# Top-k attention: the row maximum goes in with the second key product, two copies move to ScalarE, and the order of work on every engine is changed

**Profiler page.** How to read it: one execution, slowest core, us unless ns; L and a number is a source line. 1 busy time by engine, 2 the same in 40 slices (tenths; PEclk the granted TensorE clock), 3 DMA queues, 4 the chain that set the end, 5 groups by cost and what they waited for, 6 DMA issues and landing times. The chain is left out here.

```text
span 5037.6 us, 82707 instructions
## 1 busy us (share of the span) xinstructions
PE 4485.7 (89%) x24852; PEld 3424.1 (68%) x24852; DVE 3849.6 (76%) x7326; ACT 2933.5 (58%) x3142; POOL 1321.0 (26%) x3069
## 2 busy tenths in 40 slices
PE   8996799999979999999779799997999779998997
PEld 7883566666656666666556566665666569998997
DVE  5555899989989989999888899888999453334545
ACT  2222777777767777777667677776777224542002
POOL 0001343434323433333223243332343130000000
PEclk9996899999989999999999899999999989999998
DMA  5441101101111010111101010110100272225334
GB/s 176 157 144 45 28 25 41 44 23 43 29 34 40 28 39 27 43 40 29 35 22 40 23 43 20 47 39 21 43 26 19 81 225 85 104 106 180 94 95 169
DMA packets 259871, 321.70 MB, mean 64 GB/s; under 512 B 107216, under 2 KB 244784, under 8 KB 255216
## 3 DMA queue, kind: packets, MB, share of 16 engines
q1 hardware_dynamic: 247568, 286.83, 19.8%
q0 software_dynamic: 4832, 19.40, 1.2%
q10 hardware_dynamic: 6912, 9.44, 0.5%
HBM read 202.04 MB, written 113.54 MB: 63 GB/s over the span
## 5 line engine op out<-in xcount | busy, mean ns | idle before, releaser
L803 ACT ACTIVATE marks<-scores,now 128x2304 fp8e5<-128x2304 f32 x864 | 1909.6, 2210 | 58.8 <-DVE scores L840 41.1
L758 PE MATMUL ps_o<-probs,vals 128*65 128x384 f32 x3456 | 1254.6, 486 | 0.2 <-ACT probs L810 0.2
L810 ACT ACTIVATE probs<-ps_t 128x768 f32<-128x768 f32 x864 | 696.3, 806 | 926.9 <-PE ps_t L748 926.3
L728 PE MATMUL ps_s<-keys,q_rows 128*128 128x384 f32 x3456 | 855.7, 384 | 259.8 <-DVE scores L840 223.4
L743 PE MATMUL ps_t<-q_cols,keys 128*128 128x384 f32 x3456 | 1009.2, 373 | 0.0
L728 PEld LDWEIGHTS ps_s<-keys,q_rows 128*128 128x128 f32 x3456 | 628.4, 195 | 476.4 <-DVE scores L840 293.6
L840 DVE TENSOR_SCALAR_CACHE_REDUCE scores<-ps_s 128x1152 f32<-128x1152 f32 x576 | 776.3, 1348 | 158.3 <-PE ps_s L728 135.8
L875 DVE MAX8 segment_top<-low 128x8 f32<-128x576 f32 x1152 | 787.7, 745 | 12.9 <-DVE low L868 3.3
L868 DVE SCALAR_TENSOR_TENSOR low<-marks,scores 128x2304 f32<-128x2304 fp8e5 x288 | 732.7, 2544 | 0.7 <-ACT marks L803 0.7
L748 PE MATMUL ps_t<-shift,ones 128*128 128x384 f32 x1728 | 729.5, 422 | 0.0
L743 PEld LDWEIGHTS ps_t<-q_cols,keys 128*128 128x128 f32 x3456 | 641.7, 191 | 127.0 <-issue 73.9
(11 more groups left out here) (235 smaller groups left out, 6063.8 us busy)
## 6 DMA issues: line engine op xcount, KB each, us to landing
scratch_h<-h SPq DMA_DIRECT2D x16, 2304.0 KB, 7.6
h_raw<-scratch_h SPq DMA_DIRECT2D x192, 192.0 KB, 2.4
q_rows<-scratch_q_hi SPq DMA_DIRECT2D x192, 96.0 KB, 2.4
q_rows<-scratch_q_lo SPq DMA_DIRECT2D x192, 96.0 KB, 2.5
q_cols<-scratch_q_hi SPq DMA_DIRECT2D x192, 96.0 KB, 2.4
q_cols<-scratch_q_lo SPq DMA_DIRECT2D x192, 96.0 KB, 2.4
x_raw<-in_x POOLq DMA_DIRECT2D x12, 768.0 KB, 5.4
scratch_q_hi<-part_hi SPq DMA_DIRECT2D x48, 192.0 KB, 1.9
```

The lines of the kernel that those rows point to most:

```text
L728: last = nc.tensor.matmul(ps_s[:, c, 0:UQ], q_rows[:, u % 2, part, j * P:(j + 1) * P], keys[:, u // UNITS_PER_HEAD % 2, (h * 3 + c) * UQ:( ...
L758: last = nc.tensor.matmul(ps_o[0:D + 1, 0:UQ], vals[:, head, 2 * p + c], probs[:, (u * CHUNK_PAIRS + p) % 2, c], start=p == 0 and c == 0, ...
L803: nc.scalar.activation(marks[:, slot], scores[:, slot], ACT.Sign, bias=now[:, u % RING, j, 0:1], scale=-1.0, accum_out=count[:, u % RING, ...
L810: nc.scalar.activation(probs[:, n], ps_t[n][:, :, 0:UQ], ACT.Exp, scale=1.0 / RANGE).then_inc(exped.sem, 1)
```

**Old kernel.**

| what | value |
| --- | --- |
| time, median of three | 5045.31 us |
| the profiled execution's own time | 5039.3 us |
| its span | 5037.6 us |
| PE busy | 4485.7 us, 89% |
| DVE busy | 3849.6 us, 76% |
| ACT busy | 2933.5 us, 58% |
| POOL busy | 1321.0 us, 26% |
| granted TensorE clock, mean | 0.961 |
| `keep_half` on DVE, L840 | x576, mean 1348 ns |
| `lower` on DVE, L868 | x288, mean 2544 ns |
| `largest` on DVE, L875 | x1152 (four a tile), mean 745 ns |
| `count_tile` on ACT, L803 | x864, mean 2210 ns |
| `exp_pair` on ACT, L810 | x864, mean 806 ns |
| idle before the masks, L1033, from 1000 to 3500 us | 72.4 us over 68 windows, put down to "issue" |

**Computes.**

```python
q = heads(conv1x1(x, Wq, bq))        # x is 2 x 512 x 48 x 48; 8 heads of 64, N = 48 * 48 = 2304
k = heads(conv1x1(x, Wk, bk))
v = heads(conv1x1(x, Wv, bv))
scores = einsum('bhnd,bhmd->bhnm', q, k) * 64 ** -0.5
kth = top_k(scores, 128)[0][..., -1:]
masked = where(scores >= kth, scores, finfo(float32).min)
attn = softmax(masked, axis=-1)
o = einsum('bhnm,bhmd->bhnd', attn, v)
o = conv1x1(o, Wo, bo) + x           # back in the shape of x
h1 = relu(batchnorm(conv1x1(o, W1, b1), g1, be1))       # 512 -> 2048 channels
return batchnorm(conv1x1(h1, W2, b2), g2, be2) + o      # 2048 -> 512 channels
```

**Change tried.** The first matrix (`keys`, high part over low part) is still multiplied by the query's high part. The second product now takes `keys_one`, 66 rows: the high part of the keys and two rows of ones; the queries' low part stands over two rows with the negated maximum (high and low), which ScalarE copies there. That is one product where there were a second key product and one of `ones` with `shift`. Three small turns of the maxima take the place of one, `keys_one` is loaded for each head, and one of four query loads is left out. The copies of the maxima and of the output are ScalarE's. The kept scores of tile 0 have four buffers, those of tiles 1 and 2 three. The orders in `window` are new on every engine.

```diff
+KEPT_RINGS = (4, 3, 3)
...
-SCORES_AFTER = (2, 5, 6, 8)
...
+        keys_one = sb("keys_one", [D + 2, 2, N], F32R)
...
-        scores = sb("scores", [P, SLOTS, N])
+        scores = [sb(f"scores{j}", [P, KEPT_RINGS[j], N]) for j in range(UNIT)]
...
-        shift = sb("shift", [P, 2, UQ], F32R)
-        ones = sb("ones", [P, P], F32R)
...
+                sp.dma_start(keys_one[0:D, h % 2].bitcast(F32), t["k_hi"][bass.ds(hh * D, D), :]).then_inc(keys_loaded[h % 2].sem, 16)
...
+                for part, copy, name in ((0, 0, "q_hi"), (0, 1, "q_hi"), (1, 0, "q_lo"), (1, 1, "q_lo")):
+                    if buf is q_rows or part == 0 or copy == 0:
...
             def window(k, turn):
-                if there(k + 1, turn):
-                    start_search(k + 1, turn)
-                if there(k, turn):
-                    move_threshold(k, 0, turn)
                 if there(k - 2, turn):
                     pool.wait_ge(judged.sem, upto(judged, k - 2, 1, 0, turn))
                     wait_apart(pool)
                     nc.gpsimd.partition_all_reduce(all_verdict[:], verdict[:], P, bass.bass_isa.ReduceOp.add).then_inc(agreed.sem, 1)
+                if there(k + 1, turn):
+                    start_search(k + 1, turn)
+                if there(k, turn):
+                    move_threshold(k, 1, turn)
                 if there(k - 1, turn):
                     place_ranks(k - 1, turn)
-                if there(k, turn):
-                    move_threshold(k, 1, turn)
+                if there(k + 1, turn):
+                    move_threshold(k + 1, 0, turn)

             windows(pool, window)
...
-                if half == 2 * UNIT - 1:
-                    turn_maxima(u - 2, turn)
...
-                    for part in range(2):
-                        nc.tensor.matmul(out[:, 0:UQ], keys[:, head, chunk], q_cols[:, u % 2, part], start=part == 0, stop=False)
+                    nc.tensor.matmul(out[:, 0:UQ], keys[:, head, chunk], q_cols[:, u % 2, 0], start=True, stop=False)
                     for j in range(UNIT):
                         nc.tensor.matmul(out[:, j * P:(j + 1) * P], marks[:, u % RING * UNIT + j, chunk], unit8[:], start=False, stop=False)
                     if p == 0 and c == 0:
                         pe.wait_ge(shift_made.sem, upto(shift_made, u, 1, 0, turn))
-                    last = nc.tensor.matmul(out[:, 0:UQ], ones[:], shift[:, u % 2], start=False, stop=True)
+                    last = nc.tensor.matmul(out[:, 0:UQ], keys_one[:, head, chunk], q_cols[0:D + 2, u % 2, 1], start=False, stop=True)
                 last.then_inc(turned.sem, 1)
...
-                    pe.wait_ge(shift_made.sem, upto(shift_made, u - 1, 1, 0, turn))
-                    nc.tensor.matmul(ps_s[0:2 * UNIT, 0, UQ:512], neg_max[:, u % RING].bitcast(F32), unit[:], start=True, stop=True).then_inc(neg_turned.sem, 1)
+                    pe.wait_ge(kept.sem, upto(kept, min(u + 2, UNITS - 1) if turn is None else u + 2, 2 * UNIT, 2 * UNIT - 1, turn))
+                    for j in range(UNIT):
+                        last = nc.tensor.matmul(ps_s[0:2, j, UQ:512], neg_max[:, u % RING, j].bitcast(F32), unit[:], start=True, stop=True)
+                    last.then_inc(neg_turned.sem, 1)

             def window(k, turn):
-                next_unit, after = there(k + 1, turn), there(k + 2, turn)
-                if next_unit:
-                    score(k + 1, 4, turn)
-                for p in range(CHUNK_PAIRS):
-                    if p == 1:
-                        if next_unit:
-                            score(k + 1, 5, turn)
-                        else:
-                            turn_maxima(k - 1, turn)
+                def both(p):
                     if there(k - 2, turn):
-                        turned_scores(k - 2, p, turn)
-                        if p >= 1:
-                            weighted(k - 2, p - 1, turn)
-                    if p in SCORES_AFTER and after:
-                        score(k + 2, SCORES_AFTER.index(p), turn)
+                        weighted(k - 2, p, turn)
+                        if p + 2 < CHUNK_PAIRS:
+                            turned_scores(k - 2, p + 2, turn)
+
+                def score_if(u, half):
+                    if there(u, turn):
+                        score(u, half, turn)
+
                 if there(k - 2, turn):
-                    weighted(k - 2, CHUNK_PAIRS - 1, turn)
+                    turned_scores(k - 2, 0, turn)
+                    turned_scores(k - 2, 1, turn)
+                score_if(k + 1, 3)
+                both(0)
+                both(1)
+                score_if(k + 1, 4)
+                both(2)
+                score_if(k + 1, 5)
+                both(3)
+                both(4)
+                turn_maxima(k - 1, turn)
+                both(5)
+                score_if(k + 2, 0)
+                both(6)
+                score_if(k + 2, 1)
+                both(7)
+                both(8)
+                score_if(k + 2, 2)

...
+            def make_shift(u, turn):
+                act.wait_ge(neg_turned.sem, upto(neg_turned, u, 1, 0, turn))
+                nc.scalar.activation(q_cols[D:D + 2, u % 2, 1].rearrange("p (j x) -> p j x", j=UNIT),
+                                     ps_s[0:2, :, UQ:512], ACT.Copy).then_inc(shift_made.sem, 1)
+
+            def move_out(u, turn):
+                act.wait_ge(summed.sem, upto(summed, u, CHUNK_PAIRS, CHUNK_PAIRS - 1, turn))
+                act.wait_ge(out_stored.sem, upto(out_stored, u - 1, 1, 0, turn))
+                nc.scalar.activation(out_rows[:], ps_o[0:D + 1, 0:UQ], ACT.Copy).then_inc(out_moved.sem, 1)
+
             def window(k, turn):
-                tiles = [(u, r, j) for u, r in ((k, 0), (k - 1, 2), (k, 1)) for j in range(UNIT)]
-                for p, (u, r, j) in enumerate(tiles):
+                tiles = [(k - 1, 2, 1), (k, 1, 0), (k, 1, 1), (k, 1, 2), (k - 1, 2, 2), (k + 1, 0, 0), (k + 1, 0, 1), (k, 2, 0), (k + 1, 0, 2)]
+                for i, (u, r, j) in enumerate(tiles):
                     if there(u, turn):
                         count_tile(u, r, j, turn)
-                    if there(k - 3, turn):
-                        exp_pair(k - 3, p, turn)
+                    if i < UNIT and there(k - 3, turn):
+                        exp_pair(k - 3, CHUNK_PAIRS - UNIT + i, turn)
+                        if i == UNIT - 1:
+                            move_out(k - 3, turn)
+                    if i >= UNIT and there(k - 2, turn):
+                        exp_pair(k - 2, i - UNIT, turn)
+                if there(k - 1, turn):
+                    make_shift(k - 1, turn)

...
-                if half == 0:
-                    dve.wait_ge(masked.sem, upto(masked, u - RING, UNIT, UNIT - 1, turn))
+                if h == 0:
+                    dve.wait_ge(masked.sem, upto(masked, u - KEPT_RINGS[j], UNIT, j, turn))
                 dve.wait_ge(scored.sem, upto(scored, u, 2 * UNIT, half, turn))
-                nc.vector.tensor_scalar(scores[:, u % RING * UNIT + j, h * (N // 2):(h + 1) * (N // 2)].rearrange("p (c x) -> p c x", c=3),
+                nc.vector.tensor_scalar(kept_scores(u, j)[:, h * (N // 2):(h + 1) * (N // 2)].rearrange("p (c x) -> p c x", c=3),
                                         ps_s[:, :, 0:UQ], 1.0, None, ALU.mult, ALU.max,
                                         accum_out=half_max[:, u % RING, j, h:h + 1]).then_inc(kept.sem, 1)
...
                 new, mid, old = there(k + 1, turn), there(k - 1, turn), there(k - 2, turn)
+                if mid:
+                    lower(k - 1, 0, turn)
                 if new:
                     keep_half(k + 1, 0, turn)
                 if mid:
-                    lower(k - 1, 0, turn)
+                    largest(0)
                 if new:
                     keep_half(k + 1, 1, turn)
-                if mid:
-                    largest(0)
-                if new:
-                    keep_half(k + 1, 2, turn)
                 if old:
                     settle(k - 2, turn)
                     for j in range(UNIT):
                         mask(k - 2, j, turn)
                 if new:
-                    keep_half(k + 1, 3, turn)
-                if there(k - 3, turn):
-                    move_out(k - 3, turn)
+                    keep_half(k + 1, 2, turn)
                 if mid:
                     lower(k - 1, 1, turn)
                 if new:
-                    keep_half(k + 1, 4, turn)
+                    keep_half(k + 1, 3, turn)
                 if mid:
                     largest(1)
                 if new:
+                    keep_half(k + 1, 4, turn)
+                if mid:
+                    lower(k - 1, 2, turn)
+                if new:
                     keep_half(k + 1, 5, turn)
+                    negate_maxima(k + 1, turn)
                 if mid:
-                    make_shift(k - 1, turn)
-                    lower(k - 1, 2, turn)
                     largest(2)
```

(54 more changed lines are left out.)

**Estimate beforehand.** A loop between VectorE and TensorE was taken to bound the attention stage, at 34.9 us a window. The new window's 34.5 us over 96 windows saves about 40 us: 5045 - 40 = 5005 us, range 4920 to 5085 us.

**Outcome.** The kernel now needs 5.9% more time.

The kernel after takes 5339.31 us (5333.21 to 5343.74, four runs) where the kernel before takes 5044.49 us: 1.059 times as long, 95% interval 1.0569 to 1.0605, or 295 us more. That is 3.1 us for each of the 96 units.

What follows compares the result with a forecast made beforehand.

Steps and rivals of the forecast that it cites:

- The step that failed: TensorE's window: chunk pair falls from 2.81 to about 2.46 us, work to 30.3 us; two turned pairs behind the masks take 2.4.
- The sum: Attention window: 33.4 us without the gap, 34.5 with its 1.1 us average, against 34.9 now; about 40 us over 96 windows.
- the strongest way to the slower side: Before the masks: the 2.1 us gap comes in every window, each takes 35.5 us, about 5100 us; slower given 0.30.
- The order gives part back: Masks to half 4: TensorE needs 10.0 us, VectorE has 7.8 us to do, so it waits 2.2 us each window.
- A term that was mis-sized: VectorE's work from half 4 to the next masks' end, counted as 23.4 us.
- The work that leaves: One 384-column product leaves each chunk, 0.35 us a pair; VectorE loses two copies of about 0.5 us each.
- the 33.1: VectorE's work per window after losing two copies, with the 2.1 us before the masks: some 33.1 us.

**Why the prediction was wrong.**

The prediction was 5005 us, faster by 40 us; the kernel takes 5339 us. The main cause of the slowdown is the new order of work, not the new work: with nearly the same work in the old order (one 384-column product less per chunk, both copies on ScalarE) the kernel took 4845.5 us, 494 us less than the kernel after. The order costs this in two ways. At the full clock it already makes VectorE wait about 2 us in every window for a half tile of scores (half 4, the fifth of six). And it gathers TensorE's idle time into one piece of some 4.5 us, in which VectorE stands before the masks and writes them; in it TensorE's granted clock falls from 1.00 to 0.50, so that the work VectorE waits for next takes nearly twice as long.

- *The step that failed: all durations were taken at the clock of the kernel before.* The prediction shortened TensorE's work by 3 us a window, tied its start to the end of the masks, and put the idle time that this leaves at nothing. In the kernel after, the two pairs of turned scores behind the masks took 4.5 us (2058.41 to 2062.95) and not 2.4, and half 4 was taken up 12.4 us after the masks' end (2058.27 to 2070.69) and not 10.0. The granted clock over the attention stage fell from 0.97 to 0.89. The time follows this clock: with 4, 12 and 20 matmuls that nobody reads put into TensorE's wait, the stage's clock was 0.90, 0.94 and 0.97 and the kernel took 5317, 5188 and 5143 us. So 196 us came back with the clock.
- *The sum did not compare like with like.* It set the new window with an average gap before the masks (33.4 + 1.1 = 34.5 us) against an old window of 34.9 us in which the gap was the full 2.1 us. With 2.1 us in both, its own terms give 35.5 against 34.9 us, some 5100 us for the kernel, which the prediction named only as the strongest way to the slower side. If the old window is given the stage's averages as well (gap 1.1 and not 2.1 us, wait for scores 1.0 and not 0.3), the two are 34.5 us each. So the forecast of a gain of 40 us did not follow from its terms, even at the full clock; the new order with its clock restored took 5143 us.
- *The order gives part back, through 10.0 us of TensorE's work between the masks and half 4.* This was right for the full clock. With the 20 extra matmuls the clock was 1.00 in the undisturbed windows; there the masks ended at 2012.73 us and half 4 was taken up at 2022.58, 9.85 us later, with a wait of 1.98 us where 2.2 had been forecast.
- *A term that was mis-sized.* VectorE's part from half 4 to the end of the next masks was put at 23.4 us; in that same window it was 24.1 us without the gap, of which 0.3 us is a standstill that most windows lack. The gap was 1.7 us there, so the window lasted 35.7 us. Over the stage the gap came to 1.3 us a window, near the 1.1 that was forecast. What it is stays open: it stands at the same places of the loop's twelve windows each time, and where it is missing the masks begin 7.6 us after VectorE's part of the verdict, without idle time, though the verdict goes through GpSimd in every window.
- *The work that leaves.* The prediction said that a chunk pair would fall by 0.35 us, and that the two copies would free about a microsecond of VectorE's time. Right, and in the old order it was worth more than the prediction gave it in the new: the product alone left out brought 133 us (5041 to 4908 us), with the copies moved it was 195 us. But 34.9 us less two copies of 0.5 us are 33.9 us, and not the 33.1 that the prediction names as VectorE's need; the forecast of 5005 us does not use that figure.

The remaining 298 us, between the new order with its clock restored (5143 us) and the old order with nearly the same work (4846 us), are 3.1 us a window. By the averages of the attention stage, 2.2 us of it are the longer wait for scores, 0.5 us the longer gap before the masks and 0.3 us the longer standstill at the turn of the loop. The second load of the keys, the two further turns of the maxima and the shorter rings are in these 298 us too and were not taken apart from the order.

What is not settled: whether the change's work can be had in the old order as it stands. The second set of key rows takes the room of two kept tiles, and in the old order a half of the second tile is kept before the masks that free its buffer; that was not tried. Nor was it shown how much of the clock is left to win beyond 20 extra matmuls. A smaller repair of the order, halves 4 and 5 a chunk pair earlier together with 12 extra matmuls, took 5326 us against 5188: the wait for scores fell by 1.2 us a window and the wait before the masks rose by 2.4 us.

**What to carry to other kernels.**

When a change takes work from TensorE, look where its idle time will lie and not only how much of it there is. If the next work behind a wait is what another engine needs at once, a fall of the clock there is that engine's wait too; a loop that is counted with durations at the full clock then comes out too short. Compare the sum for the new loop with an old loop that has the same waits in it, averages with averages. And where three engines hand one unit around, write down every loop with its length (here the masks to half 4, the whole of TensorE's work, the verdict through GpSimd) before you move a step. Here they lay within a few microseconds of each other: when the wait for scores was shortened by 1.2 us, the wait before the masks grew by 2.4.

**What the hardware showed beyond what was expected.**

- A smaller sum of idle time went with a lower clock where it lay in a longer piece. In the old order with the lighter work this stretch has 5.9 us without TensorE work, in waits of 1.8 us at most, and the clock stayed at 1.00; in the kernel after this one has 3.8 us, with one wait of 2.66 us, behind which the clock was 0.50 for a while:

```profile
2080.00:2120.00 40.00, 34.10 (x189) 1.00 0.12 34
```

```profile
2200.00:2240.00 40.00, 36.18 (x184) 0.91 0.08 21
```

  It is a tendency of these traces: of seven such stretches from 2000 to 2280 us the old order had four at 1.00 and three at 0.96, the kernel after none above 0.91.
- Work that nobody reads made the kernel faster: 20 products in each of 92 windows, 1,840 in all, took 196 us off.
- At each turn of the loop of twelve windows VectorE stood still for up to 6.2 us before its first step in the new order, and for up to 3.2 us in the kernel before (six turns in 1000 to 3500 us, 35.7 and 18.2 us in total, put down to "issue"). What it is was not tried.
